# Attention over 4096 positions, first layer: seven of 128 blocks attended in plain single precision

**Trace summary.** One profiled execution on the slowest core, in us unless ns is written; L12 is line 12 of the kernel. 1 busy time (PEld: TensorE's weight loads), 2 busy tenths in 40 slices (PEclk: granted clock), 3 DMA queues, 4 the chain that ended last, 5 costly groups with the idle time before them and its releaser, 6 DMA issues.

```text
span 644.0 us, 7098 instructions; the slowest of 8 cores (637.3 to 644.0 us)
## 1 busy us (share of the span) xinstructions
PE 588.7 (91%) x2510; PEld 455.6 (71%) x2510; DVE 514.5 (80%) x631; ACT 504.6 (78%) x696; POOL 237.0 (37%) x108
## 2 busy tenths in 40 slices
PE   4998999999999999988788967999899989999996
PEld 3786777777777777745467945777687867887885
DVE  3899999999999999997499866999567676666334
ACT  4986999999999999997475526778577868886553
POOL 0951555556565656552044454566100000000000
PEclk9999999999999999998897976999899999999999
DMA  8200000000000000072000000000100010002000
GB/s 239 76 1 1 0 1 1 2 0 1 0 2 0 1 0 2 0 193 69 0 1 2 0 1 0 1 1 0 18 17 33 1 42 8 0 2 49 2 0 34
DMA packets 5364, 12.86 MB, mean 20 GB/s; under 512 B 1232, under 2 KB 1488, under 8 KB 5328
## 3 DMA queue, kind: packets, MB, share of 16 engines
q1 hardware_dynamic: 5328, 12.40, 6.7%
HBM read 10.29 MB, written 2.11 MB: 19 GB/s over the span
## 4 chain that ended last, share of the span: by engine, by line
PE 40%; ACT 30%; DVE 17%; issue 10%; DMA 1%; POOL 0%; SPq 0%; DVEq 0%; ACTq 0%; POOLq 0%
PE ps L715 21%; ACT phi L863 13%; ACT xs L855 6%; ACT ring_values L855 5%; DVE plo L1315 5%; DVE unit_neg L1225 4%; PE ps L709 3%; PE ps L615 3%; PE ps L472 3%; ACT prob L855 3%; PE ps L561 2%; PE ps L522 2%; PE ps L541 2%; PE ps L668 2%; DVE first_neg L1219 1%
## 5 line engine op out<-in xcount | busy, mean ns | idle before, releaser
L1315 DVE TENSOR_TENSOR plo<-prob,phi 128x1024 fp32r<-128x1024 f32 x64 | 99.4, 1554 | 38.0 <-ACT prob L972 38.0
L541 PE MATMUL ps<-phi,v_low 128*128 128x512 f32 x256 | 108.4, 424 | 10.8 <-POOL plo L1042 7.6
L522 PE MATMUL ps<-ks,qs 128*128 128x512 f32 x256 | 102.5, 400 | 1.0 <-DVE v_low L1089 0.8
L541 PE MATMUL ps<-plo,v_low 128*128 128x512 f32 x256 | 101.5, 397 | 0.0
L522 PE MATMUL ps<-v_low,qs 128*128 128x512 f32 x256 | 100.7, 393 | 0.0
L965 ACT ACTIVATE phi<-ps 128x1024 fp32r<-128x1024 f32 x64 | 65.5, 1023 | 36.9 <-PE ps L709 36.9
L1225 DVE TENSOR_REDUCE unit_neg<-ps 128x1 f32<-128x1024 f32 x48 | 58.6, 1221 | 42.9 <-PE ps L615 42.9
L931 ACT ACTIVATE ps<-ps,unit_neg 128x1024 f32<-128x1024 f32 x48 | 52.2, 1088 | 37.4 <-DVE unit_neg L1225 37.4
L541 PEld LDWEIGHTS ps<-phi,v_low 128*128 128x128 f32 x256 | 48.7, 190 | 36.9 <-POOL plo L1042 18.4
L715 PE MATMUL ps<-phi,v_low 128*128 128x512 f32 x256 | 71.5, 404 | 2.8 <-DVE att L1373 1.5
L715 PE MATMUL ps<-phi,v_high 128*128 128x512 f32 x256 | 70.3, 400 | 0.0
(11 more groups left out here) (146 smaller groups left out, 1170.8 us busy)
## 6 DMA issues: line engine op xcount, KB each, us to landing
xs<-x_in SPq DMA_DIRECT2D x16, 512.0 KB, 5.7
y_out<-xs SPq DMA_DIRECT2D x8, 256.0 KB, 2.1
att<-z_dram SPq DMA_DIRECT2D x4, 256.0 KB, 4.2
att<-w_parts SPq DMA_DIRECT2D x1, 384.0 KB, 11.9
att<-w_parts SPq DMA_DIRECT2D x1, 256.0 KB, 4.3
wo0s<-w_o SPq DMA_DIRECT2D x1, 128.0 KB, 11.5
ident<-identity SPq DMA_DIRECT2D x1, 64.0 KB, 8.2
z_dram<-rzg SPq DMA_DIRECT2D x4, 2.0 KB, 1.4
```

The costliest lines, as they stand in the source:

```text
L522: last = mm(dst[:, j, :], qs[:, t * P:(t + 1) * P], k0[:, cols(n)], start=k0 is ks, stop=k0 is k0lo)
L541: last = mm(ps[:, n % 2, :], v0[:, 2 * u + j, :], part[:, i % SLOTS, j * BANK:(j + 1) * BANK], start=u == 0 and j == 0 and part is phi, st ...
L1315: nc.vector.tensor_tensor(plo[:, u % SLOTS, :], prob[:, u % SLOTS, :], phi[:, u % SLOTS, :].bitcast(F32), ALU.subtract).then_inc(s1_lo, 1)
```

**Starting point.**

| | us |
|---|---|
| time, median of 3 runs | 644.63 |
| the profiled execution, its own time | 645.77 |
| span of its slowest core (others from 637.3) | 644.0 |
| TensorE matmuls busy in the span | 588.7 (91%) |
| VectorE busy | 514.5 (80%) |
| ScalarE busy | 504.6 (78%) |
| GpSimd busy | 237.0 (37%) |

**Reference program.**

```python
# layer 0 (64 channels inside), gamma = 0.5
q, k, v = Wq @ x + bq, Wk @ x + bk, Wv @ x + bv        # (b, 64, 4096)
energy  = einsum('bcn,bcm->bnm', q, k)
att     = softmax(energy.reshape(b, hw * hw)).reshape(b, hw, hw)
x       = gamma * (Wo @ einsum('bcm,bmn->bcn', v, att) + bo) + x
# layer 1 (32 channels in q and k, 256 in v)
energy  = einsum('bdi,bdj->bij', q, k)
x       = gamma * einsum('bcj,bij->bci', v, softmax(energy)) + x
```

**Modification.** Of each sixteen blocks of the first layer the eleventh counted from zero (11, 27, ... 107; seven in all, since the last nineteen blocks are left as they are) is neither rounded nor given a low part. TensorE multiplies it as it lies in the ring, in plain single precision, with two matmul calls instead of four; the values' tile is read as plain single precision too. The counts that others wait for leave these blocks out. Who waited for such a block's low part, so for its ring place, now waits for its attention. GpSimd's low part of the block after one waits for VectorE's low part two blocks further back.

```diff
+def whole(i):
+
+    return i < LAST and i % 16 == 11
...
         def hi_done(i):
 
-            count = len([j for j in range(i + 1) if hi_on(j) == hi_on(i)])
+            count = len([j for j in range(i + 1) if hi_on(j) == hi_on(i) and not whole(j)])
...
         def lo_done(i):
 
-            count = len([j for j in range(i + 1) if lo_on_pool(j) == lo_on_pool(i)])
+            if whole(i):
+                return s0_av, i + 1
+            count = len([j for j in range(i + 1) if lo_on_pool(j) == lo_on_pool(i) and not whole(j)])
...
             def attend0(i):
                 n, u = divmod(i, U0)
 
+                if whole(i):
+                    pe.wait_ge(s0_exp, i + 1)
+                    for j in range(2):
+                        last = mm(ps[:, n % 2, :], v0[:, 2 * u + j, :].bitcast(F32),
+                                  ring(i)[:, j * BANK:(j + 1) * BANK], start=False, stop=False)
+                    last.then_inc(s0_av, 1)
+                    return
                 pe.wait_ge(*lo_done(i))
...
-                if hi_on(i) == ON_ACT:
+                if hi_on(i) == ON_ACT and not whole(i):
                     round0(i)
...
-                    pool.wait_ge(*lo_done(i - 1))
+                    pool.wait_ge(*lo_done(i - 3 if whole(i - 1) else i - 1))
...
-                if not lo_on_pool(i):
+                if not lo_on_pool(i) and not whole(i):
                     dve.wait_ge(*hi_done(i))
```

**After the run.** Slower: a run takes 1.6% more time than it did.

The kernel takes 654.84 us (median of 4 runs, 654.18 to 655.17). Against the kernel before on the same chip the ratio is 1.0161, with a 95% interval of 1.0133 to 1.0189: slower by 8.6 to 12.2 us. Ratios here leave out disturbed executions; a median given beside one is of all runs.

The account below looks back on a forecast made before the run. ScalarE sets the first layer's pace until the first changed block uses up its tolerance, then VectorE's chain: 7 x 1.5 - 6 x 0.8 - 2.5 = +3 us, +2.4 after the tail, giving 647.0 us, range 640.5 to 650.5.

Parts of the forecast that it names:

- Savings of ScalarE and VectorE: Each changed first-layer block takes one rounding from ScalarE, about 0.95 us of its step, and one subtraction from VectorE, about 1.2.
- The price of the plain matmuls: In each changed block, four plain records step by an estimated 0.43 us instead of 0.23, costing TensorE 0.8 us more.
- TensorE's list just within: In the first layer, TensorE's own work would be about 30.8 us per sixteen blocks, just fitting.
- The evacuation 1.5 us later: VectorE's second evacuation of the next iteration waits for the plain block's attention, ending about 151.4 instead of starting at 150.00.
- ScalarE's tolerance of 2.5 to 3 us: ScalarE tolerates that much lag, since the attention freeing a rounding slot is that far ahead of the next rounding there.
- VectorE's recovery of 0.8 us per sixteen blocks: In the first layer, VectorE would win back about 0.8 us of its delay per sixteen blocks.
- The way to the other side, 639 us: The ring's lead absorbs the evacuation's wait and ScalarE keeps its saving; chance of faster by over 0.5%: 0.23.

**Why the prediction was wrong.**

The prediction named VectorE's wait and the direction, but forecast 647.0 us, +2.4, in a range up to 650.5, with a chance of 0.37 for slower by over 0.5%; measured were 654.84 us, about +10. The step that failed is that ScalarE would absorb 2.5 us of delay and VectorE win back 0.8 us per chunk; the runs showed that ScalarE waits for the chunk's maximum, which had 0.16 us to spare. A second step, that TensorE's own list would fit, failed too, without causing the loss.

**The main cause.** The plain block's place in the ring of buffers becomes free only with its attention, so VectorE's evacuation of a later block into it (energies from PSUM to SBUF) waits 2.04 us, in place of the low part that VectorE was spared; right behind it, in VectorE's list, comes the chunk's maximum, for which ScalarE then waits 2.31 us, in six of seven chunks. The interval from one chunk (sixteen blocks) to the next grew from 31.89 to 33.41 us. With nothing but that evacuation moved behind the maximum the changed kernel ran at 0.9972 of the time of the kernel before, and the interval was 31.70 us.

**Savings of ScalarE and VectorE: right, and unused.** A rounding of 0.95 us and a subtraction of 1.2 us per plain block were to go, and went: per chunk ScalarE's busy time fell from 31.90 to 31.09 us and VectorE's from 31.09 to 29.88. What ScalarE saved it spent waiting. Only in the last interval was it collected, which fell from 31.79 to 30.77 us: no later block wants the place of the seventh plain block, and TensorE has two blocks' energies fewer to make there. The Trainium skill, "Perfetto Trace Analysis", section "Identifying the Most-Contended Engine", advises to optimize the engine of highest occupancy first. Here ScalarE was that engine at 100%, and the last interval agrees; the six others show that the relief was worth nothing here while a result of another engine, with only 0.16 us to spare, came later by 1.5.

**The price of the plain matmuls: right.** Estimated were 0.43 us per record and 0.8 us more per block; measured were 1.71 to 1.73 us for the four records against 0.93, so 0.8. With those matmuls put into the kernel before, and no condition changed, its time stayed (ratio 0.9990).

**TensorE's list just within: wrong, though not the cause of the loss.** About 30.8 us per sixteen blocks were put down for TensorE, next to 31.5 for ScalarE. ScalarE relieved of 0.95 us would by these figures need 30.55, less than TensorE, so not all of its 6.6 us could go. Both figures were also low: sixteen blocks took 31.89 us before, and with the evacuation moved behind the maximum they took 31.70, with TensorE busy in 31.60 of 32 us and leading the chain of waits. Even without the main cause most of the saving was out of reach.

**The evacuation 1.5 us later: right.** It started 0.30 us after the block's attention did before (150.00 against 149.70), and 1.75 us after (121.87 against 120.12). The chunk grew by 1.53 us. One half of that was seen by itself. With nothing but the condition added to the kernel before (the evacuation waits for the attention, which stays rounded), the wait was 0.92 us and lengthened the chunk by 0.79 us. That the rest is the plain attention's 0.8 us, which counts now that something waits for it, is worked out and not shown by a run of its own: 0.79 + 0.8 is close to 1.53.

**ScalarE's tolerance of 2.5 to 3 us: wrong; this step failed.** The prediction took 2.5 us off its sum because TensorE frees ScalarE's rounding slots some 3 us before they are needed. ScalarE depends on VectorE also through the chunk's maximum, and that had 0.16 us to spare (ready at 152.56, used at 152.72), right behind the delayed evacuation. So nothing was absorbed: of the waits of ScalarE from 60 to 284 us after the change, six of 2.3 us name the maximum, one of 0.5 us a copy of the values, and none a slot.

**VectorE's recovery of 0.8 us per sixteen blocks: wrong for the same reason.** The idle time existed, but it did not help: with the maximum late, ScalarE starts the next chunk late, and VectorE's low parts wait for ScalarE's roundings (six waits of up to 0.4 us in that stretch, one before the change). The wait for the plain attention stayed at 2.0 us in each of the six chunks. The sum was 7 x 1.5 - 6 x 0.8 - 2.5, which is +3.2. Without its last two terms it is 10.5 us; with six waits and one saving, 6 x 1.53 + 0.15 - 1.02 = 8.3 us (the first interval grew by 0.15 more), it is what the profiled pair shows. With the plain block eight places earlier in the sixteen, away from the maximum, VectorE waited 2.25 us and the chunk grew by 0.45 us only: there, with nine blocks in between, ScalarE waited 1.30 us instead of 2.31, so part of the wait was made up.

**The way to the other side, 639 us: no.** The ring's lead of nineteen blocks was to absorb the wait. It does keep ScalarE supplied with blocks: no wait of ScalarE for one is in that stretch of the trace. But the maximum of a chunk is not a block of the ring; it was ready 0.16 us ahead of its use, whatever the ring held.

**What to carry to other kernels.**

Before an engine's work is cut or moved, list every result that it waits for and the time that each has to spare at its tightest point; the smallest of them, not the most frequent, says when a delay upstream begins to cost. When a change lets a buffer go later, look for the next instruction that wants it and read on in that engine's list: what stands behind the wait is delayed too, and an instruction that others wait for may be moved ahead of it. Where a removed step leaves no engine full, a chain through several engines may set the pace, as here, and the interval between two repeats of the same instruction measures it better than busy shares.

**What the runs showed of the hardware.**

A plain single-precision matmul call of 512 columns appears as two records of 592 ns. Two such calls held TensorE for 1.71 to 1.73 us, 0.86 us each, against a step of 0.23 us per rounded call: 3.7 times. The Trainium skill, "FP8 and Floating Point Precision", section "TensorE Precision Notes", has true FP32 take 4 passes through the array; the trace comes near that in time (3.7 times), and shows two records per call. Where one plain call replaces a rounded and a low-part call, TensorE pays 1.8 times (1.71 us against 0.93 per block). The granted clock was 1.00 in every window of the first layer shown here, so none of this is a matter of the clock.
